# Two attention layers and two routed layers: mask products first and scores in three blocks, turned rows moved between two projections, and row blocks loaded in pairs

## The diff under test

The mask becomes one 128 x 128 table, and an identity in bfloat16 is made beside it. A product of the two opens the sums of columns 2P:SW of each head's bank (start=True), and all score products then add (start=False); the lower queries' scores are two products of 128 columns per head instead of one of 256. The turns of step 3 and step 5 move to the end of step 2 and step 4, between the projection of queries and keys and that of values, behind a wait for the exponentials of the next step. ScalarE's second copy of the input rows waits for the values' projection that still reads the old ones. The row blocks of both expert layers are loaded with rows 2p and 2p+1 on partition p, instead of p and p+128.

```diff
-    mask32 = sb("mask32", [P, 2, 2, P])
-    mask = sb("mask", [P, 2, 2, P], BF16)
+    mask32 = sb("mask32", [P, P])
+    mask = sb("mask", [P, P], BF16)
+    identb = sb("identb", [P, P], BF16)
...
-            def activations():
+            def activations(n):
 
                 nc.scalar.activation(halves(xt_h), TC, ACT.Copy).then_inc(xt_act, 1)
+                if n is not None:
+                    act.wait_ge(v_ps, n)
                 nc.scalar.activation(halves(xt), TC, ACT.Copy).then_inc(xt_act, 1)
...
                     if hp == 5 and not final:
                         act.wait_ge(xtr_ps, i + 2)
-                        activations()
+                        activations(i * HP + HP)
...
                 nc.vector.tensor_copy(mask[:], mask32[:]).then_inc(consts, 1)
+                dve.wait_ge(ident_in, 16)
+                nc.vector.tensor_copy(identb[:], g.ident[:]).then_inc(consts, 1)
...
                 for out, q, k in heads:
-                    nc.tensor.matmul(out[:, 0:P], q[:, 0:P], k[:, 0:P], start=True, stop=True)
+                    nc.tensor.matmul(out[:, 2 * P:SW], identb[:], mask[:], start=True, stop=False)
                 for out, q, k in heads:
-                    nc.tensor.matmul(out[:, P:SW], q[:, P:T], k, start=True, stop=False)
-                for c in range(2):
-                    for h in range(2):
-                        at = slice(h * DK0, (h + 1) * DK0)
-                        last = nc.tensor.matmul(heads[h][0][:, 2 * P:SW], mask[at, 0, c, :], mask[at, 1, c, :], start=False, stop=c == 1)
+                    nc.tensor.matmul(out[:, 0:P], q[:, 0:P], k[:, 0:P], start=False, stop=False)
+                for out, q, k in heads:
+                    nc.tensor.matmul(out[:, P:2 * P], q[:, P:T], k[:, 0:P], start=False, stop=False)
+                for out, q, k in heads:
+                    last = nc.tensor.matmul(out[:, 2 * P:SW], q[:, P:T], k[:, P:T], start=False, stop=True)
                 last.then_inc(sc_ps, 1)
...
                     pe.wait_ge(scaled, s + 1)
                     pe.wait_ge(prob_done, s + 1)
-                    if hp == 3 and not first:
-                        pe.wait_ge(nrm_done, i)
-                        rows_to_columns(nrm, ntr_ps)
-                    if hp == 5 and not final:
-                        pe.wait_ge(x_in, i * 16 + 32)
-                        rows_to_columns(xin, xtr_ps)
...
                     project_qk(hp + 3)
+                    if hp == 2 and not first:
+                        pe.wait_ge(exp_done, s * 2 + 4)
+                        pe.wait_ge(nrm_done, i)
+                        rows_to_columns(nrm, ntr_ps)
+                    if hp == 4 and not final:
+                        pe.wait_ge(exp_done, s * 2 + 4)
+                        pe.wait_ge(x_in, i * 16 + 32)
+                        rows_to_columns(xin, xtr_ps)
                     pe.wait_ge(ot_done, s + 2)
                     project_v(hp + 3)
...
-                sp.dma_start(xrow[:, u], g.xs[bass.ds(row, BR)].rearrange("(h p) f -> p h f", p=P)).then_inc(x_in[u], 16)
+                sp.dma_start(xrow[:, u], g.xs[bass.ds(row, BR)].rearrange("(p h) f -> p h f", p=P)).then_inc(x_in[u], 16)
...
-                sp.dma_start(xrow[:, j % XSLOTS], g.xs[bass.ds(at(in_at, j, XROWS - BR), BR)].rearrange("(h p) f -> p h f", p=P)
+                sp.dma_start(xrow[:, j % XSLOTS], g.xs[bass.ds(at(in_at, j, XROWS - BR), BR)].rearrange("(p h) f -> p h f", p=P)
                              ).then_inc(x_in[j % XSLOTS], 16)
```

More of the change, by code:

```diff
@@ L267, in _ @@
             act.wait_ge(xtr_ps, 1)
-            activations()
+            activations(None)
             weights_high(1)
@@ L691, in _ @@
                 if s == 0:
-                    pe.wait_ge(consts, 1)
+                    pe.wait_ge(consts, 2)
                 scores(s, s)
@@ L768, in _ @@
             pe.wait_ge(loaded_c, CONSTS * 16)
-            pe.wait_ge(consts, 2)
+            pe.wait_ge(consts, 3)
             with pe.Fori(1, B - 1) as i:
@@ L2627, in layout @@
     a["before"] = (r[:, None] < r[None, :]).astype(np.float32)
-    bands = lambda m: np.concatenate([np.reshape(m, (2, DK0, P)).transpose(1, 0, 2)] * 2)
-    masked = np.where(r[None, :] > r[:, None], np.float32(MASKED), np.float32(0))
-    a["mask"] = np.ascontiguousarray(np.stack([bands(np.eye(P, dtype=np.float32)), bands(masked)], axis=1))
+    a["mask"] = np.where(r[None, :] > r[:, None], np.float32(MASKED), np.float32(0))
     return a
```

## What the kernel has to compute

```python
def half_causal_allowed(n):
    i = jnp.arange(n)[:, None]
    j = jnp.arange(n)[None, :]
    top = (i < n // 2) & (j < n // 2)
    bot = (i >= n // 2) & (j <= i)
    return top | bot
...
q = (x @ Wq + bq).reshape(b, n, h, dk).transpose(0, 2, 1, 3)
k = (x @ Wk + bk).reshape(b, n, h, dk).transpose(0, 2, 1, 3)
v = (x @ Wv + bv).reshape(b, n, h, dv).transpose(0, 2, 1, 3)
scores = jnp.einsum('bhqd,bhkd->bhqk', q / jnp.sqrt(jnp.float32(dk)), k)
scores = jnp.where(half_causal_allowed(n), scores, -jnp.inf)
attn = jax.nn.softmax(scores, axis=-1)
out = jnp.einsum('bhqk,bhkd->bhqd', attn, v)
out = out.transpose(0, 2, 1, 3).reshape(b, n, h * dv)
return out @ Wo
...
x = _layernorm(x + _L0_attn_ref(x, ...))
x = _layernorm(x + _L0_ffn_ref(x, ...))     # 8 experts, the best 2 per row
x = _layernorm(x + _L1_attn_ref(x, ...))
x = _layernorm(x + _L1_ffn_ref(x, ...))     # 8 experts, the best 2 per row, 2 shared
```

## Where the time went without the edit

| what | value |
|---|---|
| time, median of 3 runs | 1435.25 us (1434.56 to 1436.01) |
| profiled execution | 1436.9 us, span 1435.2 us, mean granted TensorE clock 0.966 |
| first attention | about 16 to 605 us of the span |
| 200 to 400 us: busy TensorE, weight loads, VectorE, ScalarE, GpSimd | 194.1, 160.7, 149.7, 131.1, 82.7 us; granted clock 1.00 |
| first expert layer's row blocks | about 635 to 825 us, 39 loads, 2.3 us each to land |
| second expert layer's row blocks | about 1297 to 1398 us, 39 loads |

### Profiler output for the unedited kernel

One profiled execution on the slowest core, in us unless ns is written; L12 is line 12 of the kernel. 1 busy time (PEld: TensorE's weight loads), 2 busy tenths in 40 slices (PEclk: granted clock), 3 DMA queues, 4 the chain that ended last, 5 costly groups with the idle time before them and its releaser, 6 DMA issues. The chain is left out here.

```text
span 1435.2 us, 34597 instructions
## 1 busy us (share of the span) xinstructions
PE 1309.6 (91%) x10910; PEld 1094.9 (76%) x10911; DVE 1004.0 (70%) x3142; ACT 939.1 (65%) x2431; POOL 621.3 (43%) x978
## 2 busy tenths in 40 slices
PE   6999999999999999939999947999999999797996
PEld 5877887878777878729999936777777777566985
DVE  5777777777777777636666647889999897463443
ACT  4666666666666666625556525787877877576873
POOL 1244344334433333423334353345656554334773
PEclk9999999999999999969999966999999999998999
DMA  7110202020202020011211152202221500203325
GB/s 253 37 63 22 74 16 82 22 82 22 81 20 82 19 83 22 9 45 44 59 55 54 40 188 77 67 27 83 83 82 34 188 12 17 88 18 93 109 79 189
DMA packets 62071, 97.65 MB, mean 68 GB/s; under 512 B 10928, under 2 KB 52016, under 8 KB 59376
## 3 DMA queue, kind: packets, MB, share of 16 engines
q1 hardware_dynamic: 51472, 76.48, 17.1%
q0 software_dynamic: 9088, 18.89, 3.9%
q10 hardware_dynamic: 1440, 1.39, 0.3%
HBM read 75.75 MB, written 62.06 MB: 96 GB/s over the span
## 5 line engine op out<-in xcount | busy, mean ns | idle before, releaser
L368 POOL TENSOR_TENSOR a_prob<-a_prob,a_rl 128x128 f32<-128x128 f32 (+1 forms) x256 | 127.9, 519 | 297.3 <-DVE a_rl L459 297.3
L261 ACT ACTIVATE a_prob<-psum,a_nmx 128x128 f32<-128x128 f32 (+1 forms) x512 | 209.8, 419 | 17.0 <-DVE a_nmx L454 17.0
L2168 DVE TENSOR_REDUCE a_nmx<-psum 128x2 f32<-128x512 f32 x256 | 170.1, 685 | 21.5 <-PE psum L1463 18.3
L298 ACT ACTIVATE a_probt<-psum 128x768 f32<-128x768 f32 x128 | 103.8, 811 | 72.9 <-PE psum L714 72.9
L1833 ACT ACTIVATE a_prob<-psum 128x1024 f32<-128x1024 f32 x128 | 127.3, 1023 | 7.0 <-PE psum L1493 6.8
L857 POOL DMA_INDIRECT yt<-m_yrow,m_dest x78 | 74.7, 957 | 131.1 <-ACT m_yrow L932 119.2
L1463 PE MATMUL psum<-k_stk,a_q_stk 96*128 96x256 f32 x512 | 117.5, 323 | 14.4 <-DVE a_nmx L2168 10.3
L306 ACT ACTIVATE a_ot<-psum,a_bias 128x256 f32<-128x256 f32 x128 | 61.0, 477 | 102.8 <-PE psum L743 102.8
L714 PE MATMUL psum<-ident,a_prob 128*128 128x128 f32 x768 | 106.0, 274 | 12.3 <-DVE a_prob L463 12.3
L453 DVE TENSOR_REDUCE a_nmx<-psum 128x2 f32<-128x256 f32 x128 | 54.3, 424 | 86.1 <-PE psum L650 86.1
L1463 PEld LDWEIGHTS psum<-k_stk,a_q_stk 96*128 96x128 f32 x512 | 79.5, 197 | 45.3 <-issue 18.4
(11 more groups left out here) (350 smaller groups left out, 3908.7 us busy)
## 6 DMA issues: line engine op xcount, KB each, us to landing
xs<-in_fill SPq DMA_DIRECT2D x144, 264.0 KB, 4.2
m_xrow<-xs SPq DMA_DIRECT2D x78, 132.0 KB, 2.3
w<-in_w SPq DMA_DIRECT2D x16, 256.0 KB, 3.5
a_yin<-yt SPq DMA_DIRECT2D x16, 256.0 KB, 2.8
f_yin<-yt SPq DMA_DIRECT2D x7, 512.0 KB, 8.7
w<-in_wr SPq DMA_DIRECT2D x2, 1284.0 KB, 7.0
yt<-m_yrow,m_dest POOLq DMA_INDIRECT x156, 2.2
xs<-in_fill_idle SPq DMA_DIRECT2D x2, 1056.0 KB, 6.3
```

The costliest lines, as they stand in the source:

```text
L261: last = nc.scalar.activation(prob[:, slot, h, at], S[:, 2 * slot + h, at], ACT.Exp, bias=nmx[:, slot, q, h:h + 1], accum_out=lsum[:, slot ...
L298: nc.scalar.activation(probt[:, hp % 2], PT[:, :, 0:SW], ACT.Copy).then_inc(pt_done, 1)
L368: last = nc.gpsimd.tensor_tensor(prob[:, slot, 0, at], prob[:, slot, 0, at], rl[:, slot, 0, q:q + 1].to_broadcast(prob[:, slot, 0, at].sha ...
L2168: nc.vector.reduce_max(nmx[:, :, h:h + 1], bank.rearrange("p (q k) -> p q k", q=QB), AX.X, negate=True).then_inc(mx_done, 1)
```

## Expected

The prediction took TensorE's own order to bound the first attention. From 1435 us it took 8 for the moved turns, 0 for the score block and 1 for loads, giving 1426; it forecast 1427 us, range 1413 to 1439.

## On the chip

The kernel needs nearly the same time, 0.16% more.

The changed kernel takes 1437.64 us (median of 32 runs, 1435.9 to 1441.86) against 1435.99 us for the kernel before (32 runs, 1431.95 to 1438.54): ratio 1.0016, 95% interval 1.001 to 1.0023. It is a little slower, by about 2 us, where 8 us less were forecast. The profiled execution of it spans 1439.4 us and lies in the upper part of its own runs, so its 4.2 us over the span before are not all due to the change.

The account below looks back on a forecast made before the run.

Parts of the forecast that it names:

- "TensorE sets the pace" in every step: First attention, 128 steps: TensorE, busy 194 of 200 us in mid-stage, bounds them; other engines count only where it waits.
- The score block is neutral, 0.97 us: Score block of each first-attention step: expected 0.97 us as before, between 0.87 and 1.07, so no gain or loss.
- Exposed weight loads of the short blocks as the risk, +13 us: Score block: three short blocks pay for exposed weight loads, 1.07 us a step, +13 us over 128 steps.
- Both waits for the turned rows, 4.8 us, are regained: First attention: scores wait 0.17 us twice a sequence for copies of turned rows; both waits vanish, 4.8 us in all.
- A third of the 11.0 us wait for probabilities is regained: First attention: VectorE gets on earlier, taking 3.5 us off TensorE's 11.0 us wait for normalised probabilities.
- Mask load and paired rows, at most 1 us: Stage openings: smaller mask and paired rows change loads waited for only there, gaining at most 1 us.
- The strongest counter-case of the prediction, 1440 us: Whole kernel: +13 us for exposed weight loads against -8, ending at 1440 us; slower by over 0.2% had chance 0.2.

## Afterwards

### Why the prediction was wrong

The main cause: the new score block costs about 5 us where the forecast put nothing (with it alone the kernel took 1442.14 us, ratio 1.0035), and the moved turns give back only about 2 where it put 8 (with them alone 1434.36 us, ratio 0.9987). The three parts alone multiply to 1.0035 x 0.9987 x 0.9991 = 1.0013; together they measured 1.0016, the same within the intervals. In the step lengths they don't simply add: the block alone adds 0.45 us a sequence and the moved turns alone take 0.15, together they add 0.19, because the block's 0.12 us at step 3 are hidden once the turns have moved.

Step p is the work on head pair p, of 8 in a sequence, and its length is taken from the first turn of its probabilities to that of the next step.

- **"TensorE sets the pace" in every step.** This was the premise, from 194 busy us in 200. It holds in steps 0, 4 and 6, and in step 2 behind a wait for VectorE. In steps 1 and 7, and in step 3 once its wait for turned rows is gone, the values' product starts 1.81 us after the turns' first whatever stands between, since it needs ScalarE's copy of the turned probabilities. With the mask products left out altogether, 0.15 to 0.2 us less work a step, these steps kept their 3.87 us and step 5 its 4.78. Multiplying a difference by 128 steps was the wrong sum; the busy share could not show it, because rows of overlapping products cover a wait of 0.1 us.
- **The score block is neutral, 0.97 us.** This step failed in size, and the mis-sized term is the pair of full-height mask products. The forecast took 0.11 us for the pair, 0.32 for the first block and 0.54 for the two short ones. Measured were 0.22, 0.33 and 0.54 (0.22 + 0.32), 1.09 us in all. The 0.11 came from a pace of 0.053 a mask product, read where four half-height ones took 0.21 us ahead of a product of 128 rows; ahead of products of 64 rows the same four took 0.13, so some 0.08 of the 0.21 went with the change of height and not with the number of products. The block begins 0.06 us sooner after the turns, so steps 0 and 4 pay 0.05 us. Step 2 pays 0.19: behind the wait for queries and keys the block is 0.13 longer, and that wait ends 0.06 later. With the pair put ahead of that wait, step 2 fell from 4.42 to 4.16 us (4.09 without any masks) and the kernel to 1431.95 us.
- **Exposed weight loads of the short blocks as the risk, +13 us.** Wrong cause. The 256 columns cut in two take 0.22 + 0.32 us where one block took 0.44 and the masks behind it 0.21. The 0.32 is 0.10 more than the 0.22 of the same products with their like behind them: here a product of 128 rows follows. In the changed kernel with half-height masks in front, and the same three blocks, the stretch was 0.94 us and the kernel took 1432.78 us, so cutting the 256 columns is not what costs. What costs is the height of the masks: 0.21 us for the pair up to the first score product against 0.13 us for four half-height ones. The Trainium skill's page "TensorEngine Tiling (Array Packing)", section "Key Properties", says that changing the tiling mode drains TensorE. The 0.10 us of this trace would fit with that, but no run here measures a drain by itself. Changes between 64 and 128 rows around the score block are as many in both kernels, two a step; the masks changed from the 64-row side to the 128-row side.
- **Both waits for the turned rows, 4.8 us, are regained.** Half right. The waits went, and step 3 fell from 4.02 to 3.87 us. Step 5 stayed at 4.78: its end is set by VectorE, which in the traces runs without a pause from the queries and keys of step 4 through the router's choices (gap, casts, one-hot) to the maxima and the normalised probabilities. Worth: 0.15 us a sequence, 2 us.
- **A third of the 11.0 us wait for probabilities is regained.** Failed for the same reason. It grew to 13.0 us: ahead of step 6 TensorE now waits 0.75 us a sequence instead of 0.61, in the changed kernel and with the turns moved alone. I took a shorter wait of ScalarE (3.9 us) for a sooner start of VectorE, though VectorE was not waiting for it.
- **Mask load and paired rows, at most 1 us.** Borne out as far as it can be measured (ratio 0.9991, 0.998 to 1.0002, for the paired rows alone).

The strongest counter-case of the prediction, 1440 us, had the right direction, and that it lies 2 us from the measured 1437.64 is luck: its two terms, +13 us for exposed weight loads and -8 for the turns, measured about +5, for the masks' height, and -2. That the measured time lies inside the stated range, 1413 to 1439, is luck of the same kind: the upper end stands for those +13 us. The sum gave 1426 us and the forecast says 1427; nothing hangs on that.

### What to carry to other kernels

Measure a step from one fixed product to the same product of the next step, position by position, before multiplying anything by the number of steps: a position whose length stays the same while its work shrinks is set by another engine. A product that does not need the data waited for belongs ahead of the wait. When products of different heights alternate, keep a small helper product at the height of its neighbours.

### What the runs showed of the hardware

- Two products of 64 rows and 128 columns (two heads, float32, each two records in the trace) took 0.22 us with products of the same kind on both sides, 0.32 us as the last ahead of a product of 128 rows, and also 0.32 us as the first behind one.
- The time of one execution depends on where the clock falls, in stretches the change doesn't touch. TensorE waits 2.48 us ahead of the first turns of probabilities in all of these profiles. From 22 to 27 us the mean granted clock was then 0.66 in the profile before and in the one after (part of the stretch at 1.2 GHz, the rest at 2.4), and the first step took 5.25 and 5.30 us. It was 1.00 in the profile of the paired rows alone, with 3.90 us, and 0.50 in that with the mask pair ahead of the wait for queries and keys, with 6.66:

```profile
22.00:27.00 5.00, 4.34 (x29) 3.21 (x30) 2.00 (x8) 2.04 (x8) 1.34 (x3) 0.66 0.73 243
```

```profile
22.00:27.00 5.00, 4.95 (x51) 3.94 (x51) 2.96 (x10) 3.89 (x13) 1.38 (x4) 1.00 0.92 297
```

(Before, then paired rows alone: the window, its length, busy time of TensorE, its weight loads, VectorE, ScalarE and GpSimd, granted clock, DMA share, GB/s.) Differences of 2 us between the spans of two single profiles are therefore no evidence here.
